# Attention on one core: the spread of the row maximum and of the inverse sums in two f32r halves, and products four tiles behind the scores

### What does this kernel compute?

```python
def _L1_conv_ref(x, Wq, Wk, Wv, gamma):
    B, C, H, W = x.shape                 # 4, 256, 56, 56
    xt = x.reshape(B, C, H * W)
    q = jnp.einsum('oc,bcn->bon', Wq, xt)
    k = jnp.einsum('oc,bcn->bon', Wk, xt)
    v = jnp.einsum('oc,bcn->bon', Wv, xt)
    energy = jnp.einsum('bon,bom->bnm', q, k)
    attn = jax.nn.softmax(energy, axis=-1)
    out = jnp.einsum('bcm,bnm->bcn', v, attn).reshape(B, C, H, W)
    return gamma * out + x
...
x = _L0_conv_ref(x, ...)   # grouped convolutions in 32 paths with batch norms
x = _L1_conv_ref(x, ...)
```

### What does the change do?

LAG goes from 3 to 4, and the transposes of the maximum move from the last step of a stage (27) to step 26, of 29 steps now. The maximum and the inverses are each split into a high half rounded to f32r and a low half; each half is laid on its half of one shared diagonal and spread by one f32r matmul, where before one f32 matmul spread the unsplit value from a diagonal of its own. The inverses are worked out on VectorE at step 5 of the next stage, not at the end of their own. Later steps of the output move by two or three.

```diff
-LAG = 3
-
-AT_SPREAD, AT_SCALE, AT_ADD, AT_RESIDUAL = 4, 8, 12, 20
+LAG = 4
+
+AT_INVERT, AT_SPREAD, AT_SCALE, AT_ADD, AT_RESIDUAL = 5, 8, 11, 14, 22
+AT_TURN = NMT + 1
...
-    diag = place("diag", [QSUB, 4, QSUB])
-    inv_diag = place("inv_diag", [QSUB, 4, QSUB])
+    diag = place("diag", [QSUB, 2, 4, QSUB], F32R)
+    ones_r = place("ones_r", [QSUB, PART], F32R)
...
-            def spread(values, out):
+            def spread(values, half):
 
                 return dve.tensor_tensor(
-                    out[:, :, :],
+                    diag[:, half],
                     ident[0:QSUB, 0:QSUB].unsqueeze(1).to_broadcast([QSUB, 4, QSUB]),
                     values[:, :].unsqueeze(2).to_broadcast([QSUB, 4, QSUB]), ALU.mult)
...
-                dve.wait_ge(maxq_done, g + 1)
-                spread(max_q, diag).then_inc(diag_done, 1)
+                dve.wait_ge(maxq_done, 3 * g + 1)
+                copy(max_hi[:, :], max_q[:, :]).then_inc(maxq_done, 1)
+                dve.wait_ge(maxq_done, 3 * g + 2)
+                dve.tensor_tensor(max_lo[:, :], max_q[:, :], max_hi[:, :].bitcast(F32),
+                                  ALU.subtract).then_inc(maxq_done, 1)
+                spread(max_hi.bitcast(F32), 0).then_inc(diag_done, 1)
+                dve.wait_ge(maxq_done, 3 * g + 3)
+                spread(max_lo, 1).then_inc(diag_done, 1)
...
-                dve.wait_ge(inv_step, 2 * g + 2)
-                spread(inv_q, inv_diag).then_inc(inv_diag_done, 1)
+                dve.wait_ge(inv_step, 4 * g + 2)
+                copy(inv_hi[:, :], inv_q[:, :]).then_inc(inv_step, 1)
+                dve.wait_ge(inv_step, 4 * g + 3)
+                dve.tensor_tensor(inv_lo[:, :], inv_q[:, :], inv_hi[:, :].bitcast(F32),
+                                  ALU.subtract).then_inc(inv_step, 1)
+                spread(inv_hi.bitcast(F32), 0).then_inc(inv_diag_done, 1)
+                dve.wait_ge(inv_step, 4 * g + 4)
+                spread(inv_lo, 1).then_inc(inv_diag_done, 1)
...
+                    if late and i == AT_INVERT:
+                        inverses(g - 1)
                     if late and i == AT_SCALE:
                         scale_out(g - 1)
...
                 if ahead:
                     maxima(g + 1)
-                inverses(g)
 
             def scores_of(n, before):
+                if before is not None:
+                    inverses(n - 1)
...
             batch(BATCH - 1, False)
+            inverses(NALL - 1)
             scale_out(NALL - 1)
...
             def spread_max(g):
-                pe.wait_ge(diag_done, g + 1)
-                mm(ps[:, BANK_MAX, 0:CHUNK], ones[0:QSUB, :],
-                   diag[:, :, :].rearrange("p a n -> p (a n)")).then_inc(maxb_done, 1)
+                for half in range(2):
+                    pe.wait_ge(diag_done, 2 * g + half + 1)
+                    ins = mm(ps[:, BANK_MAX, 0:CHUNK], ones_r[:, :],
+                             diag[:, half].rearrange("p a n -> p (a n)"),
+                             start=half == 0, stop=half == 1)
+                ins.then_inc(maxb_done, 1)
...
-                    if ahead and i == NMT + LAG - 1:
+                    if ahead and i == AT_TURN:
                         turn_max(g + 1)
```

More of the change, by code:

```diff
@@ L249, in conv_attention_kernel @@
     o_buf = place("o_buf", [PART, HALVES, CHUNK])
-    diag = place("diag", [QSUB, 4, QSUB])
-    inv_diag = place("inv_diag", [QSUB, 4, QSUB])
+    diag = place("diag", [QSUB, 2, 4, QSUB], F32R)
+    ones_r = place("ones_r", [QSUB, PART], F32R)
     max_q = place("max_q", [QSUB, 4])
+    max_hi = place("max_hi", [QSUB, 4], F32R)
+    max_lo = place("max_lo", [QSUB, 4])
     inv_q = place("inv_q", [QSUB, 4])
+    inv_hi = place("inv_hi", [QSUB, 4], F32R)
+    inv_lo = place("inv_lo", [QSUB, 4])
     l1_end = cursor[0]
@@ L409, in conv_attention_kernel @@
     max_turned = sem("max_turned")
+    ones_rounded = sem("ones_rounded")
     maxq_done = sem("maxq_done")
@@ L1145, in _ @@
             lows(len(PIECES) - 1, at)
+            copy(ones_r[:, :], ones[0:QSUB, :]).then_inc(ones_rounded, 1)
             def running_max(n, i):
@@ L1183, in inverses @@
                 dve.reciprocal(inv_q[:, :], ps[0:QSUB, BANK_SUM, 0:4]).then_inc(inv_step, 1)
-                dve.wait_ge(inv_step, 2 * g + 1)
+                dve.wait_ge(inv_step, 4 * g + 1)
                 dve.tensor_scalar(inv_q[:, :], inv_q[:, :], c1("gamma")[0:QSUB], None,
                                   ALU.mult).then_inc(inv_step, 1)
-                dve.wait_ge(inv_step, 2 * g + 2)
-                spread(inv_q, inv_diag).then_inc(inv_diag_done, 1)
+                dve.wait_ge(inv_step, 4 * g + 2)
[6 more added lines that the diff above has]
+                spread(inv_lo, 1).then_inc(inv_diag_done, 1)
             def scale_out(g):
@@ L1521, in spread_inverses @@
             def spread_inverses(g):
-                pe.wait_ge(inv_diag_done, g + 1)
-                mm(ps[:, BANK_SUM, 0:CHUNK], ones[0:QSUB, :],
-                   inv_diag[:, :, :].rearrange("p a n -> p (a n)")).then_inc(inv_spread, 1)
+                for half in range(2):
+                    pe.wait_ge(inv_diag_done, 2 * g + half + 1)
+                    ins = mm(ps[:, BANK_SUM, 0:CHUNK], ones_r[:, :],
+                             diag[:, half].rearrange("p a n -> p (a n)"),
+                             start=half == 0, stop=half == 1)
+                ins.then_inc(inv_spread, 1)
             def stage(b, j, ahead, late, following):
@@ L1531, in stage @@
                         qk(b, j + 1, i)
-                    if following and not ahead and i % 2 == 0:
+                    if following and not ahead and i % 2 == 0 and i // 2 < T_UNITS:
                         t_of(b, i // 2)
-                    if ahead and i == NMT + LAG - 1:
+                    if ahead and i == AT_TURN:
                         turn_max(g + 1)
@@ L1563, in batch @@
                 stage(b, NCH - 1, False, True, following)
+            pe.wait_ge(ones_rounded, 1)
             scores_of(0, None)
```

### What did one profiled run look like?

One profiled execution on the slowest core, in us unless ns is written; L12 is line 12 of the kernel. 1 busy time (PEld: TensorE's weight loads), 2 busy tenths in 40 slices (PEclk: granted clock), 3 DMA queues, 4 the chain that ended last, 5 costly groups with the idle time before them and its releaser, 6 DMA issues.

```text
span 3077.5 us, 46929 instructions
## 1 busy us (share of the span) xinstructions
PE 2793.8 (91%) x12817; PEld 2352.8 (76%) x12817; DVE 2301.4 (75%) x3435; ACT 1619.5 (53%) x2868; POOL 1461.8 (47%) x1000
## 2 busy tenths in 40 slices
PE   6996488888888699999989999998999998999997
PEld 3885355555555589889878999877998887899996
DVE  3317699999999667777847787775777785677777
ACT  4214243433432356666636666654666664566665
POOL 3000599999996024444513445441444443344455
PEclk9998688888887799999999999999999999999999
DMA  6000222222221401111331111132111124010000
GB/s 186 0 0 0 74 57 69 64 76 69 65 76 39 174 31 42 54 42 50 111 109 43 43 54 60 42 129 81 43 60 53 43 79 133 22 37 24 24 24 18
DMA packets 121003, 184.48 MB, mean 60 GB/s; under 512 B 22514, under 2 KB 110898, under 8 KB 120882
## 3 DMA queue, kind: packets, MB, share of 16 engines
q1 hardware_dynamic: 120914, 183.37, 18.9%
HBM read 111.57 MB, written 51.38 MB: 53 GB/s over the span
## 4 chain that ended last, share of the span: by engine, by line
PE 71%; DVE 12%; issue 11%; DMA 2%; ACT 2%; SPq 1%; DVEq 1%; POOL 1%; POOLq 0%; ACTq 0%
PE ps L1278 70%; DVE buf L1097 6%; DMA xq_lo<-lo_spill 1%; DVE p_lo L1161 1%; DVE p_f L1228 1%; DVE stats L1079 1%; ACT scores L863 1%; DVE row_max L1154 1%; DMA x_ring<-in_x 0%; PE ps L1501 0%; SPq L464 0%; DVEq L1086 0%; DVE v_lo L1213 0%; ACT y_raw L794 0%; DVE path_w L275 0%
## 5 line engine op out<-in xcount | busy, mean ns | idle before, releaser
L738 POOL TENSOR_TENSOR p_sum<-p_f,p_sum 128x448 f32<-128x448 f32 (+1 forms) x644 | 761.0, 1182 | 683.9 <-DVE p_lo L1161 681.6
L1278 PE MATMUL ps<-staged,path_w 98*128 98x448 f32 x1792 | 571.8, 464 | 127.2 <-DVE buf L1097 87.1
L1154 DVE TENSOR_TENSOR row_max<-ps,row_max 128x448 f32<-128x448 f32 (+1 forms) x644 | 399.4, 620 | 358.0 <-ACT scores L863 357.5
L1097 DVE SCALAR_TENSOR_TENSOR buf<-ps,buf 128x896 f32<-128x896 f32 x625 | 630.4, 1079 | 4.7 <-PE ps L1278 0.8
L1278 PEld LDWEIGHTS ps<-staged,path_w 98*128 98x128 f32 x1792 | 384.6, 236 | 314.2 <-DVE buf L1097 246.0
L890 ACT ACTIVATE p_hi<-p_f 128x448 fp32r<-128x448 f32 (+1 forms) x700 | 404.2, 577 | 338.9 <-PE ps L1278 333.9
L1161 DVE TENSOR_TENSOR p_lo<-p_f,p_hi 128x448 fp32r<-128x448 f32 (+1 forms) x700 | 540.5, 773 | 3.1 <-ACT p_hi L890 1.4
L1278 PE MATMUL ps<-p_hi,v_hi 128*128 128x448 f32 (+1 forms) x1400 | 523.3, 374 | 20.0 <-DVE p_lo L1161 19.5
L711 POOL TENSOR_TENSOR buf<-buf,buf 128x896 f32<-128x896 f32 x243 | 513.0, 2111 | 54.0 <-ACT buf L821 36.3
L1278 PE MATMUL ps<-xq_hi,t_hi 128*128 (+3 forms) x1400 | 528.2, 377 | 0.9 <-DVE v_lo L1126 0.9
L1278 PE MATMUL ps<-p_lo,v_hi 128*128 128x448 f32 (+1 forms) x1400 | 513.2, 367 | 0.0
(11 more groups left out here) (162 smaller groups left out, 2701.0 us busy)
## 6 DMA issues: line engine op xcount, KB each, us to landing
xq_hi<-hi_spill SPq DMA_DIRECT2D x43, 448.0 KB, 4.0
xq_lo<-lo_spill SPq DMA_DIRECT2D x43, 448.0 KB, 4.6
x_ring<-in_x SPq DMA_DIRECT2D x28, 448.0 KB, 4.3
staged<-y_hi SPq DMA_DIRECT2D x224, 56.0 KB, 1.9
x_again<-in_x SPq DMA_DIRECT2D x28, 448.0 KB, 3.5
s_spill<-buf SPq DMA_DIRECT2D x28, 448.0 KB, 3.2
x_res<-s_spill SPq DMA_DIRECT2D x28, 448.0 KB, 4.1
out<-o_buf SPq DMA_DIRECT2D x28, 448.0 KB, 2.9
```

What stands on the lines that cost most here:

```text
L738: pool.tensor_tensor(p_sum[0:m, :], p_f[0:m, i % FRING], (p_f[0:m, 0] if i == 1 else p_sum[0:m, :]), ALU.add)\
L1097: dve.scalar_tensor_tensor(acc, ps[:, s:s + 2, 0:CHUNK], 0.0, acc if i or like else x_again[0][:, :, :], ALU.max, ALU.add).then_inc(dve_re ...
L1154: dve.tensor_tensor(row_max[0:m, :], ps[0:m, i % SRING, 0:CHUNK], scores[0:m, 0] if i == 1 else row_max[0:m, :], ALU.max)\
L1278: return nc.tensor.matmul(out, lhsT, rhs, start=start, stop=stop)
```

### How fast was the old version?

| | |
|---|---|
| time, median of 3 (lowest to highest) | 3079.3 us (3076.82 to 3082.4) |
| profiled execution: time, span | 3080.36 us, 3077.5 us |
| TensorE matmul, weight load busy | 2793.8 us (91%), 2352.8 us (76%) |
| VectorE busy | 2301.4 us (75%) |
| ScalarE busy | 1619.5 us (53%) |
| GpSimd busy | 1461.8 us (47%) |
| mean granted TensorE clock | 0.938 |

### What did the forecast say?

TensorE's unbroken chain of attention instructions was taken as the bound: 3079 - 22 (cheaper spreads) + 5 (waiting for the second half) + 1 (the very end) = 3063 us, range 3054 to 3076.

### What happened to the run time?

Change in run time: +1.7%.

The changed kernel takes 3132.6 us (median of 4, 3130.79 to 3132.91) against 3078.3 us: ratio 1.0172, 95% interval 1.0159 to 1.0186. It is 54 us slower, where a faster kernel, at 3063 us, was forecast.

A forecast was written before the change was run, and what follows sets the result against it.

The forecast's parts named there:

- From batch to batch TensorE is one unbroken chain: Attention part: 174 TensorE instructions in 35.63 us, 0.205 us each; issuing less saves time if no new wait appears.
- The spreads get cheaper by 0.79 us a chunk: Spreads of maximum and inverses, 0.85 and 0.76 us, each become 0.41 us; over 28 chunks 22 us saved.
- The transposes can come earlier by two tiles' products at no price: Stage end: transposes come earlier by about two tiles' products, 2.4 us; no wait of their own was counted.
- the last low half comes 1.2 us later: Stage end: last low half waits for one more tile's products, 1.2 us, and VectorE issues it ahead of the reduction.
- 0.2 us a stage of waiting for the diagonal's second half: Spread of the maximum: VectorE's chain, 1.1 us longer, makes the second half wait some 0.2 us per chunk, 5 us in all.
- The strongest way to the other side: Row sum's last GpSimd addition and second diagonal: 1.2 us wait per chunk, 34 us against 22, 3091 us; slower overall: 0.07.
- The inverses leave the stage's end, which gives back little: First subtraction starts earlier, but TensorE has four score tiles before needing its result, so little is gained.
- the longer chain on VectorE costs 5 us: Two small operations and a second diagonal before the maximum's second half: 1.1 us more per chunk, 5 us waiting in all.
- The very end grows by about 1 us: End of the kernel: VectorE's work grows by about 1 us, added to the sum.

### Why was the prediction wrong?

The forecast was 3063 us (3054 to 3076), faster; the kernel takes 3132.6 us against 3078.3, 54 us slower. The spreads got cheaper nearly as forecast; what was missed stands around them.

**The main cause.** A lag of four tiles behind a ring of three slots of rounded exponentials. It alone, put on the kernel before, cost 25.6 us (3103.5 against 3078.0); taken out of the changed kernel, it gave back 25.1 us (3107.5 against 3132.6). ScalarE rounds a tile only when the products of the third tile before it are done. One step more of lag makes all of this one step later against the scores. In mid-stage that costs nothing: in the twenty middle stages of the changed kernel no matmul waits for a low half. At the end of a stage TensorE has no more scores to make, goes through products at 1.2 us a tile, and catches up with the ring. In the changed kernel the transposes, at step 26, are the first to stand still there: 1.2 to 1.7 us in each of the 24 stages that make scores, 38.1 us in all against 5.1. With the transposes a step later that wait was back at 5.1, but the time only fell to 3126.7, as the products waited for low halves and the row sum for its last addition. On the kernel before, with the transposes in the last step, the lag's 25.6 us are about half ends of stages (11.6 us in the twenty middle ones, where the product of tile 23 starts 0.6 us late) and half the three passages between batches (12.2 us), where it made the loads of keys late.

The residual's two normalisations on ScalarE (1.40 us) moved from step 20 to 22, into the same chain of the changed kernel, and were not put back alone. With the lag at 3 and the normalisations at step 22 the wait of the transposes was 5.1 us, and with a lag of 4 and the normalisations at step 20 the kernel lost its 25.6 us, so they are not the cause; the timeline of one stage leaves them some 0.2 us of the 1.45 that TensorE waits.

**The second cause.** The residual's addition went from step 12 to 14. In the last stage of three batches, the store of the output and then the loads of the next batch's keys stand behind it in one queue. It alone, on the kernel before, cost 12.5 us (3090.4 against 3078.0); put back alone in the changed kernel, it gave 10.6 (3122.0), and with the lag already at 3, 17.4 (3090.1 against 3107.5). With both put back 42.5 us are gone, more than the 25.1 and 10.6 one by one. Both make the same loads late: TensorE's longest wait for them is 2.4 us before, 6.7 with the addition alone, 9.0 in the changed kernel, and the granted clock falls to 0.50 there: in the passage read, 0.50 in the 4 us in which TensorE stands idle and in the 4 us after them, and 0.75 in the next 4, with products 0.37 us apart instead of 0.20 for some 4 us. The Trainium skill (TensorE: Matmul & The Clock Gate, "What's actually happening") names 1.2 and 2.4 GHz as the two states and idleness as the reason for the lower; the trace agrees, with 0.97 in the stretch in which TensorE stops and 0.50 in the two after it.

**Step by step.**

- *From batch to batch TensorE is one unbroken chain, so what it issues less is time saved, as long as no new wait appears.* The row read is one piece of 35.63 us within one stage. Between batches the kernel before already waited for the keys, up to 2.4 us at a time, and it is there that 30.9 of the 54 us were lost.
- *The spreads get cheaper by 0.79 us a chunk.* Nearly right in the changed kernel: 0.85 to 0.49 and 0.76 to 0.41, 0.71 us.
- *The transposes can come earlier by two tiles' products at no price.* This is the step that failed. The prediction read how far TensorE's own work moved, and noted that the last low half comes 1.2 us later, but didn't see that the same late rounding stands ahead of the last score tile's copy on ScalarE, which the running maximum and so the transposes need. The transposes' own wait stood in the sum at nothing; it is 1.2 to 1.7 us a stage, 33.0 us more than before. What the sum did allow for, 0.2 us a stage of waiting for the diagonal's second half, is not there: TensorE waits for a diagonal twice in all, 3.3 us.
- *The strongest way to the other side: the row sum's last addition makes TensorE wait 1.2 us a chunk, 3091 us.* It pointed at the right place, the end of the stage one tile later, and at the wrong receiver. The wait on the row sum showed only when the transposes moved a step later, 14.6 us at the weight loads.
- *Nothing was said of the moved output steps.* The addition's two steps alone cost 12.5 us on the kernel before.
- *The inverses leave the stage's end, which gives back little; the longer chain on VectorE costs 5 us.* Both too kind once the lag is back at 3. With lag and addition both put back, a middle stage takes 64.1 us on average, as before: the saving is gone again. In each of the twenty middle stages the inverses, now worked out among the tiles (2.8 us of VectorE in the stage read), make one of TensorE's products wait 0.3 to 0.7 us for its low half, 11.1 us in all. The spread of the maximum takes 0.68 us there on average and not 0.49; in the stage read the second half is done at 1308.57, after the spread's first product has started at 1308.37. The saving in these stages is thus 0.50 us each, 10 us, against 11.1 lost, and they measure 0.9 us longer together. In the last stage of all the same wait is 2.4 us. A lag of 4 hides it in the middle stages of the changed kernel, where no such wait stands. These are readings of one trace; no run put the inverses back alone.
- *The very end grows by about 1 us.* With lag and addition put back, the time from the last spread of a maximum to the end is 58.3 us against 56.2. By the traces the rest of what keeps that kernel behind the kernel before (spans 3087.6 and 3077.5 us) is 4.6 us in the passages and 2.4 us in the first stage; they were not taken apart.

### What carries over to other kernels?

A lag of four tiles behind a ring of three slots cost more than it hid here. Before raising a lag, look at the end of the loop, where the engine has only the lagging half left and catches up with the ring, and at every engine's program for what stands behind the wait for a slot. Whether a fourth slot would have made the lag of four pay was not run. Before moving a step that ends in a store, look at what is queued behind the store: here two steps of an addition on GpSimd, an engine busy for 47% of the time, cost 12.5 us. A saving of instructions on the bounding engine counts only if the engine that feeds it has the time to prepare it where it now stands.

### What did the runs show of the hardware?

Some VectorE operations of the longer chain took 1 us more than others of the same shape. Timeline of after, VectorE and GpSimd:

```profile
1306.72 2.64 POOL L744 TENSOR_TENSOR p_sum<-p_f,p_sum 96x448 f32<-96x448 f32 x2 [0.64 <-DVE p_lo L1169]
...
1308.25 1.59 DVE L1175 TENSOR_TENSOR diag<-ident,max_hi 112x448 fp32r<-112x448 f32 x1
1309.76 0.61 DVE L1175 TENSOR_TENSOR diag<-ident,max_lo 112x448 fp32r<-112x448 f32 x1
...
1322.49 1.21 DVE L1199 TENSOR_SCALAR inv_q<-inv_q,vec 112x4 f32<-112x4 f32 x1
...
1322.52 1.16 POOL L744 TENSOR_TENSOR p_sum<-p_f,p_sum 128x448 f32<-128x448 f32 x1 [0.64 <-DVE p_lo L1169]
```

A diagonal of the same shape takes 1.59 us while additions on GpSimd run until 1309.36, and 0.61 us right after. The multiply of 4 columns takes 1.21 us beside a GpSimd addition; in the kernel before it took 0.23, at a stage's end where none ran. The Trainium skill (SBUF — State Buffer, "Who interferes with whom") says that VectorE instructions with two SBUF inputs contend with a GpSimd instruction that reads SBUF, that `tensor_scalar` can as well, and that the one that comes second blocks. The trace agrees that they contend, with 1.0 us lost in each, and for the diagonal also in the order, as GpSimd's additions had begun at 1306.72. For the multiply the order is not shown: its record starts 0.03 us before that of the addition, and yet it is the multiply that took longer. Moving the inverses from the stage's end, where GpSimd is idle, into the next stage put them beside GpSimd's additions.
